# B and C projections of an SSD mixer as seven block products with block sums on GpSimd and VectorE

### Which function is being tuned?

```python
h = layernorm(x) * (1 + ca) + sa
# the mixer
x = silu(causal_conv(h @ Wx.T))                 # (8, 1024, 512)
z = h @ Wz.T
b = (x @ Wb.T).reshape(8, 1024, 8, 64)          # B projection, Wb is (512, 512)
c = (x @ Wc.T).reshape(8, 1024, 8, 64)          # C projection, Wc is (512, 512)
dt = softplus(x @ Wdt.T + b_dt)
y = ssd_scan(x, b, c, dt, -exp(log_a)) + d * x  # recurrent state, done in 8 chunks of 128 tokens
x1 = x_in + ga * ((groupnorm(y) * silu(z)) @ Wout.T)
# the feed-forward block on the 127 tokens that a router picks per sequence
h2 = layernorm(x1) * (1 + cb) + sb
picked = top-k of h2 @ router_w; proc = (attention and MLP on h2[picked]) * router weight
out = x1 + gb * (h2, with the picked rows replaced by proc)
```

### What was edited?

Each 512 x 512 x 512-token product pair (B and C over one half) is seen as a 2 x 2 block product: the weight matrix in four blocks `W11, W12, W21, W22` (B is fed by the first two, C by the last two) and the 512 tokens of a half in two quarters of 256. Seven block products replace eight (Winograd's form). The sums of weight blocks are made once by GpSimd (`weight_sums`); the sums of activation blocks are made by GpSimd four to a half (`x_half_sums`), in the space of `hT`; products that share a partial result accumulate in the same PSUM bank after ScalarE has copied its earlier content, and VectorE adds six bank contents to the copies per half (`bc_add`). The matmuls have a moving operand of 256 columns in place of 512.

To make room in SBUF `Wout` and the gate row are loaded again in every batch (`out_weights`), and the buffer of the rotary step becomes part of `Eg`. The second norm's rows (ScalarE) and the base rows (VectorE) move from the first B/C half to its end and to the start of the scan; the mask's copies go from VectorE to ScalarE; the router's gate and the angles are computed after `dt_rows`.

```diff
+        W11, W12 = wb_s[:, 0:KD, :], wb_s[:, KD:KC, :]
+        W22, S1, S2, S3, S4 = (ws_s[:, i, :, :] for i in range(5))
...
+        bc_order = [(J_P(0, p, g), 2 * (p in (2, 5, 3)) + g) for p in (1, 2, 6, 7, 5, 4, 3) for g in range(2)]
...
+            def weight_sums():
+
+                pool.wait_ge(wload2, 16 * len(mixer_loads))
+                g.tensor_tensor(S1, S3, W22, ALU.add).then_inc(weights_summed, 1)
+                pool.wait_ge(weights_summed, 1)
+                g.tensor_tensor(S2, S1, W11, ALU.subtract).then_inc(weights_summed, 1)
+                g.tensor_tensor(S3, W11, S3, ALU.subtract).then_inc(weights_summed, 1)
+                pool.wait_ge(weights_summed, 2)
+                g.tensor_tensor(S4, W12, S2, ALU.subtract).then_inc(weights_summed, 1)
+
+            def x_half_sums(b, half):
+
+                t, n = x_sums(b), 4 * half
+                x11, x12 = (xT[:, 0:KD, quarter(half, first)] for first in (True, False))
+                x21, x22 = (xT[:, KD:KC, quarter(half, first)] for first in (True, False))
+                if half:
+                    pool.wait_ge(*proj.full(b, J_P(0, 4, 1)))
+                elif b < NB - 1:
+                    pool.wait_ge(*proj.full(b, J_Z(1, 3)))
+                elif later(b):
+                    pool.wait_ge(gd_ready, at(gd_ready, b - 1, 8))
+                pool.wait_ge(xT_ready, at(xT_ready, b, KC * half + 2))
+                g.tensor_tensor(t[:, 0], x12, x11, ALU.subtract).then_inc(x_summed, 1)
+                pool.wait_ge(x_summed, at(x_summed, b, n + 1))
+                pool.wait_ge(xT_ready, at(xT_ready, b, KC * half + 4))
+                g.tensor_tensor(t[:, 1], x22, t[:, 0], ALU.subtract).then_inc(x_summed, 1)
+                g.tensor_tensor(t[:, 2], x22, x12, ALU.subtract).then_inc(x_summed, 1)
+                pool.wait_ge(x_summed, at(x_summed, b, n + 2))
+                g.tensor_tensor(t[:, 3], x21, t[:, 1], ALU.subtract).then_inc(x_summed, 1)
...
@@ ScalarE
+            def bc_copy(b, half, p, g):
+
+                q = J_P(half, p, g)
+                act.wait_ge(*proj.full(b, q))
+                a.activation((BT if p in (1, 6) else CT)[:, half, 2 * g:2 * g + 2, quarter(0, p in (1, 4))],
+                             proj.bank(q)[:, :].rearrange("p (m n) -> p m n", m=2), ACT.Copy
+                             ).then_inc(proj.drain(q), 1)
...
@@ VectorE
+            def bc_add(b, half, p, g):
+
+                q, prior = J_P(half, p, g), J_P(half, {2: 1, 5: 7, 3: 6}[p], g)
+                dve.wait_ge(*proj.full(b, q))
+                dve.wait_ge(*proj.read(b, prior))
+                dst = (CT if p == 5 else BT)[:, half, 2 * g:2 * g + 2, quarter(0, p == 2)]
+                v.tensor_tensor(dst, dst, proj.bank(q)[:, :].rearrange("p (m n) -> p m n", m=2), ALU.add
+                                ).then_inc(proj.drain(q), 1)
...
@@ TensorE
+            def bc_product(b, half, p, g):
+
+                q = J_P(half, p, g)
+                pe.wait_ge(*proj.prev(b, q))
...
+                w = {1: W11, 2: W12, 3: S4, 4: W22, 5: S1, 6: S2, 7: S3}[p]
+                for i in range(2):
+                    m = 2 * g + i
+                    for k in range(KD):
+                        ins = t_.matmul(proj.bank(q)[:, i * HALF // 2:(i + 1) * HALF // 2], w[:, k, m * P:(m + 1) * P],
+                                        rhs[:, k, :], start=p in (1, 2, 5) and i + k == 0, stop=True,
+                                        skip_group_check=p not in (1, 2, 5) or i + k > 0)
+                ins.then_inc(proj.fill(q), 1)
...
@@ TensorE, order within a batch
-                bc_proj(b, 0, (0, 1, 2))
+                for p in (1, 2):
+                    bc_product(b, 0, p, 0)
+                    bc_product(b, 0, p, 1)
+                bc_product(b, 0, 6, 0)
                 if f is not None:
                     ffn_rank(f)
-                bc_proj(b, 0, (3,))
+                bc_product(b, 0, 6, 1)
                 if f is not None:
                     ffn_idx(f)
-                bc_proj(b, 0, (4, 5, 6, 7))
-                dt_proj(b)
+                for p in (7, 5, 4, 3):
+                    bc_product(b, 0, p, 0)
+                    bc_product(b, 0, p, 1)
+                bc_product(b, 1, 1, 0)
+                bc_product(b, 1, 1, 1)
...
@@ VectorE, order within a batch
                 if f is not None:
                     ffn_rank(f)
+                bc_add(b, 0, 2, 0)
+                bc_add(b, 0, 2, 1)
+                if f is not None:
+                    ffn_onehot(f)
                 conv(b, 1, 0)
...
+                conv_tap(b, 1, 1, 0)
+                bc_add(b, 0, 5, 0)
+                conv_tap(b, 1, 1, 1)
+                bc_add(b, 0, 5, 1)
+                conv_tap(b, 1, 1, 2)
...
-                if f is not None:
-                    for j in range(1, 4):
-                        base(f, j)
-                    ffn_scores(f)
+                bc_add(b, 1, 2, 1)
+                if f is not None:
+                    ffn_scores(f, (0, 1))
+                bc_add(b, 1, 5, 0)
...
+                bc_add(b, 1, 3, 1)
+                if f is not None:
+                    for i, j in enumerate(BASE_ORDER):
+                        base(f, j, i)
                 scan(b, last)
```

More of the change, by code:

```diff
@@ L79, with __init__, fill, drain @@
 class Ring:
-    def __init__(self, banks, filled, drained, short=0):
-        self.banks, self.filled, self.drained, self.short = banks, filled, drained, short
+    def __init__(self, banks, order, order_last, filled, drained):
+        self.banks, self.filled, self.drained = banks, filled, drained
+        self.place, self.slots, self.slots_last = {}, {}, {}
+        for slots, jobs in ((self.slots, order), (self.slots_last, order_last)):
+            count = [0] * 4
+            for job, i in jobs:
+                self.place[job] = i
+                slots[job] = count[i]
+                count[i] += 1
     def bank(self, q):
-        return self.banks[q % 4]
+        return self.banks[self.place[q]]
     def slot(self, b, q):
-        return q - 8 if self.short and b == NB - 1 and q >= self.short else q
+        return (self.slots_last if b == NB - 1 else self.slots)[q]
+    def fill(self, q):
+        return self.filled[self.place[q]]
+    def drain(self, q):
+        return self.drained[self.place[q]]
     def full(self, b, q):
-        return self.filled[q % 4], at(self.filled[q % 4], b, self.slot(b, q) // 4 + 1)
+        return self.fill(q), at(self.fill(q), b, self.slot(b, q) + 1)
     def read(self, b, q):
-        return self.drained[q % 4], at(self.drained[q % 4], b, self.slot(b, q) // 4 + 1)
+        return self.drain(q), at(self.drain(q), b, self.slot(b, q) + 1)
     def prev(self, b, q):
-        return self.drained[q % 4], at(self.drained[q % 4], b, self.slot(b, q) // 4)
+        return self.drain(q), at(self.drain(q), b, self.slot(b, q))
 def adaln_block(nc, x, wxT, wzT, wbT, wcT, wdtT, woT, cols, bdt, loga, mask, pos, rw, rb,
@@ L234, in adaln_block, with h2_, x_sums, quarter @@
         xin = BT[:, 0, :, :].rearrange("p a n -> p (a n)").rearrange("p (t n) -> p t n", t=T)
-        h2 = EC[:, 0:T * D].rearrange("p (t n) -> p t n", t=T)
+        def h2_(b):
+            if b == NB - 1:
+                rows = EC[:, 0:T * D]
+            elif b == NB - 2:
+                rows = zs[:, 2:4, :].rearrange("p k n -> p (k n)")
+            else:
+                rows = hT[:, :, :].rearrange("p k n -> p (k n)")
+            return rows.rearrange("p (t n) -> p t n", t=T)
+        def x_sums(b):
+            rows = zs[:, 0:2, :] if b == NB - 1 else hT[:, :, :]
+            return rows.rearrange("p k (i n) -> p (k i) n", i=2).rearrange("p i (k n) -> p i k n", k=KD)
+        def quarter(half, first):
+            o = half * HALF + (0 if first else HALF // 2)
+            return slice(o, o + HALF // 2)
+        W11, W12 = wb_s[:, 0:KD, :], wb_s[:, KD:KC, :]
+        W22, S1, S2, S3, S4 = (ws_s[:, i, :, :] for i in range(5))
         wog_s = CT[:, 0, 0:2, :].rearrange("p a n -> p (a n)").rearrange("p (k n) -> p k n", k=KC)
-        rwc, cg, sg = CT[:, 1, 0, 0:D], CT[:, 1, 0, D:2 * D], CT[:, 1, 1, 0:D]
+        ga_row = CT[:, 0, 2, 0:D]
+        rwc = CT[:, 1, 0, 0:D]
         def parts(src, first):
@@ L386, in adaln_block @@
         scattered = sig("scattered", 16)
[L389 to L404, removed]
+        def ring(name, banks, order, order_last):
+            jobs = [sum(i == k for _, i in order) for k in range(4)]
+            return Ring(banks, order, order_last, [sig(f"{name}_filled{k}", jobs[k]) for k in range(4)],
+                        [sig(f"{name}_drained{k}", jobs[k]) for k in range(4)])
@@ new lines, in adaln_block, with J_H, J_X, J_Z @@
+        J_DT, J_UT, J_CUM, J_L, J_R = "DT", "UT", "CUM", "L", "R"
+        def J_H(half, k):
+            return "H", half, k
+        def J_X(half, m):
+            return "X", half, m
+        def J_Z(half, m):
+            return "Z", half, m
```

(119 more changed lines are left out.)

314 lines of the change are left out of this document (183 added, 131 removed).

### Where does the old version spend its time?

One profiled execution on the slowest core, in us unless ns is written; L12 is line 12 of the kernel. 1 busy time (PEld: TensorE's weight loads), 2 busy tenths in 40 slices (PEclk: granted clock), 3 DMA queues, 4 the chain that ended last, 5 costly groups with the idle time before them and its releaser, 6 DMA issues.

```text
span 1374.5 us, 26844 instructions
## 1 busy us (share of the span) xinstructions
PE 1322.1 (96%) x10510; PEld 820.4 (60%) x10517; DVE 959.7 (70%) x2665; ACT 656.1 (48%) x1297; POOL 358.5 (26%) x455
## 2 busy tenths in 40 slices
PE   8999999999999999999999999999999997999985
PEld 3447645676457665586456764576655863567643
DVE  2526797587874788667975878747886679747772
ACT  4534543645445652545436454455625454363313
POOL 3006301361105301162012611054010720125130
PEclk9999999999999999999999999999999998999998
DMA  8004001220003100320012200032003300131010
GB/s 283 0 14 127 24 9 50 63 83 31 27 25 92 53 32 27 85 84 18 15 50 63 83 31 27 25 79 66 31 27 73 96 17 16 50 63 52 31 51 4
DMA packets 56909, 71.51 MB, mean 52 GB/s; under 512 B 8264, under 2 KB 43464, under 8 KB 56784
## 3 DMA queue, kind: packets, MB, share of 16 engines
q1 hardware_dynamic: 50768, 63.45, 15.8%
q0 software_dynamic: 6016, 6.35, 1.8%
HBM read 51.61 MB, written 18.11 MB: 51 GB/s over the span
## 4 chain that ended last, share of the span: by engine, by line
PE 88%; DVE 7%; issue 2%; ACT 1%; DMA 1%; POOL 0%; POOLq 0%; SPq 0%; DVEq 0%
PE ps L1646 47%; PE ps L1830 8%; PE ps L1718 4%; PE ps L1766 4%; PE ps L1970 2%; PE ps L1729 2%; PE ps L1980 2%; PE ps L1708 2%; PE ps L1781 2%; PE ps L1738 2%; PE ps L1935 2%; PE ps L1901 1%; PE ps L1749 1%; PE ps L1664 1%; PE ps L1634 1%
## 5 line engine op out<-in xcount | busy, mean ns | idle before, releaser
L1646 PE MATMUL ps<-xT,wb_s 128*128 128x512 f32 x512 | 233.3, 602 | 3.6 <-ACT xT L783 3.6
L1646 PE MATMUL ps<-xT,wc_s 128*128 128x512 f32 x512 | 225.4, 593 | 0.0
L1646 PEld LDWEIGHTS ps<-xT,wc_s 128*128 128x128 f32 x512 | 96.1, 190 | 112.3 <-issue 111.9
L1646 PEld LDWEIGHTS ps<-xT,wb_s 128*128 128x128 f32 x512 | 94.2, 191 | 113.4 <-issue 104.8
L1203 DVE TENSOR_TENSOR Mt<-ps,Eg 128x512 f32<-128x512 f32 x128 | 82.4, 686 | 106.5 <-ACT Eg L834 80.4
L1110 DVE SCALAR_TENSOR_TENSOR xT<-xc,cols_s,xT 128x512 f32<-128x512 f32 x192 | 134.8, 748 | 2.7
L1646 PE MATMUL ps<-hT,wx_s 128*128 128x512 f32 x256 | 117.6, 603 | 2.1 <-ACT hT L741 2.1
L1646 PE MATMUL ps<-hT,wz_s 128*128 128x512 f32 x256 | 112.8, 593 | 0.1
L1830 PE MATMUL ps<-CT,xT 128*128 128x256 f32 x512 | 111.9, 379 | 0.9 <-DVE xT L1294 0.9
L808 ACT ACTIVATE BT<-ps 128x512 f32<-128x512 f32 x64 | 37.9, 593 | 152.0 <-PE ps L1646 152.0
L1830 PEld LDWEIGHTS ps<-CT,xT 128*128 128x128 f32 x512 | 97.2, 190 | 17.8 <-issue 5.0
(11 more groups left out here) (301 smaller groups left out, 2459.5 us busy)
## 6 DMA issues: line engine op xcount, KB each, us to landing
EC<-carry_scratch SPq DMA_DIRECT2D x32, 512.0 KB, 9.0
xr<-x SPq DMA_DIRECT2D x8, 1024.0 KB, 8.8
x_scratch<-xr SPq DMA_DIRECT2D x32, 256.0 KB, 2.1
out<-EC SPq DMA_DIRECT2D x32, 256.0 KB, 2.1
BT<-x SPq DMA_DIRECT2D x7, 1024.0 KB, 5.8
modrow<-mod_scratch SPq DMA_DIRECT2D x8, 512.0 KB, 5.9
w_s<-w SPq DMA_DIRECT2D x2, 1024.0 KB, 11.5
BT<-x SPq DMA_DIRECT2D x2, 512.0 KB, 5.8
```

Source lines behind the costliest of these rows:

```text
L1646: ins = t_.matmul(bank[:, :], w[:, k, m * P:(m + 1) * P], rhs[:, k, half * HALF:(half + 1) * HALF], start=k == 0, stop=k == nk - 1)
```

### How long did it take before?

| | before |
|---|---|
| time, median of 3 runs | 1377.66 us (1374.58 to 1378.58) |
| profiled execution, span | 1374.5 us |
| TensorE matmul busy | 1322.1 us (96%) |
| TensorE weight load busy (overlaps) | 820.4 us (60%) |
| VectorE busy | 959.7 us (70%) |
| ScalarE busy | 656.1 us (48%) |
| GpSimd busy | 358.5 us (26%) |
| TensorE's share of the chain that ended last | 88% |

### What did the forecast say?

The prediction took TensorE to bound the kernel: 1377.7 us, less 60 us of product time, plus 12 us of new waiting, gives 1329 us, with a range of 1314 to 1350 us.

### Faster or slower?

Change in run time: +1.6%.

The changed kernel took 1399.88 us (median of 4 runs, 1397.28 to 1400.49) against 1377.75 us before (median of 4). The ratio is 1.0164, with a 95% interval of 1.0145 to 1.0183: 1.6% slower, where 1329 us was forecast.

What follows compares the result with a forecast made beforehand.

Steps and rivals of the forecast that it cites:

- TensorE bounds the kernel, so matmul time taken out comes off the end.: Whole kernel: TensorE is busy 1322.1 of 1374.5 us, so removed matmul time shortens the total unless another engine is waited for.
- 57 to 67 us of product time fall away, taken as 60.: B and C products: seven in place of eight, in 256-column matmuls, cut 458.7 us by 57 to 67 us; 60 taken.
- GpSimd idles in that stretch, so its 82 us should hide.: B and C products: GpSimd's 64 added sums, 82 us, hide since GpSimd idles and they are needed only after two products.
- VectorE is nearly empty at the scan's start (1.29 of 8 us), where 8 us of base rows go.: Scan's start: VectorE, busy 1.29 of 8 us, has room for the 8 us of base rows moved there.
- 1 to 2 us of new waiting per batch, 12 us in all, because TensorE comes to the ranking 2 us sooner and VectorE is full.: Ranking and attention steps: added VectorE additions and waits for bank copies cost 1 to 2 us per batch, about 12 us.
- The strongest way to the other side: VectorE, slowed by GpSimd's sums, falls behind in every batch, 1385 us.: Every batch: full VectorE beside GpSimd's sums falls some 9 us behind, eating the 60 us: 1385 us; slower given 0.07.

### Why was the prediction wrong?

**The main cause.** The change put twelve float32 VectorE operations (the base rows of the output, each operation reading two SBUF tensors) at the start of every scan, where GpSimd's carry column products also read SBUF. Side by side they held each other up: the twelve took 13.0 us and not 8.3, VectorE masked the first scores late, and TensorE stood still up to 4.8 us in every scan but the first, 32.5 us in all against 3.3, and was then granted half its clock, for 3.4 us in the middle batches. With one wait that keeps GpSimd back until the base rows are done, nothing left out, the twelve took 8.3 us and the kernel 1374.2 us in place of 1399.9, though VectorE then stood 2 to 3 us per batch for a slower load of the next input, which gave part back. With two thirds of the base row work cut away it took 1356.8 us, 43 us less, and the scans were as long as before the change (41.4 to 42.4 us in place of 46.3 to 47.6).

**The second cause.** GpSimd's new sums run beside VectorE's ranking and delay it by 2.1 us in the middle batch looked at; TensorE waited 16.5 us in all for it (1.5 in each of six batches, 4.5 in the last, and 3.2 in the tail that were there before), and in most batches the clock fell behind that wait too. With the first half's sums cut to 8 columns the wait was gone in those six batches and the kernel took 1378.8 us, 21 us less. With both the base rows and the sums cut it took 1339.2 us.

**Point by point.**

- *TensorE bounds the kernel, so matmul time taken out comes off the end.* Right while VectorE keeps up: with both cuts, which leave out part of the base rows and of the sums, the kernel was 2.9% faster than before (ratio 0.9715, 0.9689 to 0.9741).
- *57 to 67 us of product time fall away, taken as 60.* Mechanism right, size too large. In the timeline eight instructions of 256 columns take 1.73 us up to the next group and eight of 512 columns 3.43 us. Per batch that is 16 x 3.43 = 54.9 us against 28 x 1.73 = 48.4 us, so 6.5 us, 52 us over eight batches. The busy times of the groups hold the overlap at their edges, and the sum took them for spacings. The shorter products did cover their weight loads, as forecast (196 ns for a load, 216 ns from product to product).
- *GpSimd idles in that stretch, so its 82 us should hide.* This step failed. Its sums were ready in time, but time on an idle engine was taken to be free for the others, and it was not for VectorE: the ranking comes 2.1 us later.
- *VectorE is nearly empty at the scan's start (1.29 of 8 us), where 8 us of base rows go.* This step failed worst: the base rows took 13.0 us there, and TensorE stood 4.8 us. The same stretch of the profile showed GpSimd busy 4.38 of 8 us, and it was not asked what the two would do to each other. Also the gap was no longer there in full: before, VectorE ended its stage 3.1 us ahead of the first scores and then idled 10.7 us; after, the added block sum of the last product ended 0.1 us ahead of them, which left 8.0 us to the end of the decay exponentials, for 8.3 us of work even unhindered.
- *1 to 2 us of new waiting per batch, 12 us in all, because TensorE comes to the ranking 2 us sooner and VectorE is full.* It was about 43 us in these two places alone (32.5 - 3.3 and 16.5 - 3.2, over what was there before), 1 us more per batch in front of the first scores, which now need an addition after the last product (read from the timeline, not tried by a run), and the slow clock behind the waits, for which the sum had no term. At the ranking itself the wait was 1.5 us per batch, within the 1 to 2 us, but that is luck: TensorE did come 1.8 us sooner, and with GpSimd's sums cut that made no wait in six of seven batches. The mean granted clock fell from 0.991 to 0.971, which over 1398.8 us is 41 us at full speed not granted, against 12 before; with both cuts it was 0.989.
- *The strongest way to the other side: VectorE, slowed by GpSimd's sums, falls behind in every batch, 1385 us.* That was the way it went, with the larger part at the scan and not in the ranking, and it was given 7%. Its own numbers do not quite meet: 9 us in eight batches against 60 saved make 1390, in seven 1381.

**What could have been read beforehand.** The kernel before had the sign. One VectorE addition of 256 columns with both inputs in SBUF (L1528, x1s + hs) runs there just as GpSimd scales tokens, and its mean was 1043 ns; one of the same shape with GpSimd quiet (L1517, x1s + xs) took 424 ns. In the trace of the kernel before:

```profile
753.04 1.05 POOL L607 TENSOR_TENSOR xT<-xT,cols_s 128x512 f32<-128x512 f32 x1 [3.28 <-PE ps L1729]
753.24 1.13 DVE L1528 TENSOR_TENSOR ftmp<-ftmp 128x256 f32<-128x256 f32 x1
```

In the changed kernel the base rows (two SBUF inputs) went from 0.69 us to as much as 1.76 us. Beside them one operation of each engine is done every 1.68 us, little less than the 0.69 + 1.27 = 1.96 us of both one after the other. The masking of scores (one input in PSUM, L1352) kept its mean of 0.69 us with GpSimd at work beside it. Two rows of the changed kernel's timeline show that, at the same time in the same scan:

```profile
769.88 1.29 DVE L1352 TENSOR_TENSOR Mt<-ps,Eg 128x512 f32<-128x512 f32 x2 [0.64 <-PE ps L1951]
...
769.94 2.52 POOL L707 TENSOR_TENSOR EC<-EC,CT 128x512 f32<-128x512 f32 x2
```

The Trainium skill, page "SBUF — State Buffer", section "SBUF: two separate sides", says that VectorE and GpSimd share one pair of SBUF ports as an exclusive lock for a whole instruction, and that a VectorE operation with two SBUF inputs is caught in it only against a GpSimd operation that reads SBUF. The traces agree in which operations are slowed and nearly in the price: 1.68 us for one of each against 1.96 in strict turn.

**What stays open.** How much of the 60 us between the changed kernel and the one with both cuts is slow clock and how much plain waiting was not taken apart by a run. The traces show 32.5 - 3.3 and 16.5 - 4.6 us of waits gone, 41 us, and TensorE busy 19 us less with as many instructions (1275.9 us against 1294.9), which fits the clock (0.989 and 0.971). Whether the scattered store or the added loads of the output weights slow the load of the next input, once the scan's start is no longer late, was not tried. Whether base rows spread over the scan, with nothing left out, would reach that time was not tried.

### What carries over to other kernels?

When work is moved to an idle stretch of VectorE, look at the same stretch of GpSimd: here two float32 operations with all their inputs in SBUF nearly took turns (1.68 us for one of each, 0.69 and 1.27 us alone). Of the two, the one on the path to TensorE sets the price, and one wait that orders them can be worth more than the overlap. And a saving on the engine that bounds uses up the slack of the one behind it: here TensorE came to the ranking 1.8 us sooner where VectorE had 2.7 us to spare, which did no harm by itself, but left 0.9 us for a delay of 2.1.

### What did the runs show of the hardware?

A short stop can cost TensorE more than its length. Behind a 1.5 us wait for the ranking and the narrow products that follow it, the granted clock was 0.50 of full speed for 3.4 us in five of the six middle batches, while in the sixth, with the same wait of 1.48 us, it stayed at full speed (B/C stages of 71.5 and 70.4 us). With GpSimd held back the same waits brought the slow clock in two of the six batches, with the base rows cut in three. The slowdown by sharing hits both engines: GpSimd's four carry products took 6.62 us beside the base rows and 5.15 us when they ran after them.
